# Attention over pairs of heads: key differences from the projection's bank, one normalising operation for both heads, output products of two pairs summed in PSUM

### Which function is being tuned?

```python
def attn(y, Wq, bq, Wk, bk, Wv, bv, Wo, bo):            # H = 16, D_K = D_V = 64
    q = (einsum('bnd,ed->bne', y, Wq) + bq).reshape(b_s, n, H, D_K).transpose(0, 2, 1, 3)
    k = ...; v = ...                                     # likewise
    att = softmax(einsum('bhqd,bhkd->bhqk', q, k) / 8, axis=-1)
    out = einsum('bhqk,bhkd->bhqd', att, v).transpose(0, 2, 1, 3).reshape(b_s, n, H * D_V)
    return einsum('bne,de->bnd', out, Wo) + bo
x = x + attn(layernorm(x), ...)
x = x + ffn(layernorm(x), ...)    # 2 shared experts, 16 routed ones with the top 4 gated
```

### What was edited?

The key differences read the first operand from the projection's PSUM bank, with the bias added in the same operation, rather than from `kt` in SBUF; the query projection, which writes the same bank, now waits for them. The reciprocals and the products of `normalise` cover both heads in one operation each, and the row of maxima (`max_row`) comes before the product. The output products of two pairs are added up in one PSUM bank by six matmuls in a row, and `add_wo` and `out_proj` run for pairs 1, 3, ..., 13, 14, 15; `oT_hi` and `oT_lo` have two buffers.

```diff
@@ -29,7 +29,7 @@
 
 MAX_AT = {0: (1, 2), 2: (1, 3), 4: (2, 0), 6: (2, 1)}
 ACT_AT = dict(gate_row=0, k_in=3, w_hi=0, q_hi=7, v_hi=11, o_hi=12, rexp=1, ln=3, ln_hi=0)
-DVE_AT = dict(acc=0, rden0=6, k_step=4, k_lo=14, norm0=7, q_lo=8, v=11, rden1=7, norm1=8, row=8, o_lo=12, gates0=2,
+DVE_AT = dict(acc=0, rden=6, k_step=4, k_lo=14, norm=8, q_lo=8, v=11, row=7, o_lo=12, gates0=2,
               gates1=3, gates2=4, gates3=10, gates4=11, x1=0, stats0=1, stats1=2, stats2=6, ln=0,
               ln_lo=0, diff=0, bias=0, gate_lo=2)
 
@@ -146,8 +146,8 @@
         p_lo = sb("p_lo", [P, 2, NB, N], BF16)
         rden = sb("rden", [P, 2, NB], F32)
         o_sb = sb("o_sb", [P, NB, P], F32)
-        oT_hi = sb("oT_hi", [P, N], BF16)
-        oT_lo = sb("oT_lo", [P, N], BF16)
+        oT_hi = sb("oT_hi", [P, 2, N], BF16)
+        oT_lo = sb("oT_lo", [P, 2, N], BF16)
         sel = sb("sel", [P, RC, P], BF16)
         warm = sb("warm", [P, N], BF16)
         a_lo = sb("a_lo", [P, 3, N], BF16)
@@ -218,6 +218,12 @@
 
         def row_place(x, h):
             return mrows[h * DH:h * DH + 1, x % 2, :].rearrange("o (t q) -> o t q", q=P)
+
+        def adds_up(x):
+            return x % 2 == 1 or x == X - 2
+
+        def sums(x):
+            return sum(adds_up(j) for j in range(x + 1))
 
         def max_steps(x):
             return {s: (x + dx, t) for s, (dx, t) in ({0: FIRST_MAX_AT, 1: SECOND_MAX_AT}.get(x, MAX_AT)).items() if x + dx < X}
@@ -372,9 +378,9 @@
 
             def o_hi(x):
                 act.wait_ge(S["oT"], x + 1)
-                if x > 0:
-                    act.wait_ge(S["wo"], x)
-                act.activation(oT_hi[:, :], ps_m[:, 0, :], ACT.Copy).then_inc(S["oTh_ok"], 1)
+                if x > 1:
+                    act.wait_ge(S["wo"], x // 2)
+                act.activation(oT_hi[:, x % 2, :], ps_m[:, 0, :], ACT.Copy).then_inc(S["oTh_ok"], 1)
 
             def route_exp(b):
                 act.wait_ge(S["diff_ok"], b + 1)
@@ -551,8 +557,10 @@
 
             def key_steps(x):
                 dve.wait_ge(S["k_in"], x + 1)
-                nc.vector.tensor_tensor(blocks(x, NB, NB - 1), blocks(x, 0, NB - 1), blocks(x, 1, NB - 1),
-                                        ALU.subtract).then_inc(S["kstep_ok"], 1)
+                col = x % PAIRS + PAIRS
+                nc.vector.scalar_tensor_tensor(out=blocks(x, NB, NB - 1), in0=proj_bank(x, 0)[:, 0:(NB - 1) * P],
+                                               scalar=b_col[:, col:col + 1], in1=blocks(x, 1, NB - 1),
+                                               op0=ALU.add, op1=ALU.subtract).then_inc(S["kstep_ok"], 1)
 
             def keys_lo(x):
                 first = 0 if x == 0 else NB - 1
@@ -586,18 +594,17 @@
                 dve.wait_ge(S["smax0"], h * NB + t + 1)
                 nc.vector.tensor_reduce(mx0[:, h, t:t + 1], first_max_bank(h, t), AX.X, ALU.max).then_inc(S["max0_ok"], 1)
 
-            def normalise(e, part):
-                h = e % 2
-                o = ps_o[:, h, 0:NB * (DH + 1)].rearrange("p (t c) -> p t c", c=DH + 1)
+            def normalise(x, part):
+                o = ps_o[:, :, 0:NB * (DH + 1)].rearrange("p h (t c) -> p h t c", c=DH + 1)
                 if part == 0:
-                    dve.wait_ge(S["pv"], place_of(e // 2, h, NB - 1) + 1)
-                    nc.vector.reciprocal(rden[:, h, :], o[:, :, DH]).then_inc(S["rden_ok"], 1)
+                    dve.wait_ge(S["pv"], 8 * (x + 1))
+                    nc.vector.reciprocal(rden[:, :, :], o[:, :, :, DH]).then_inc(S["rden_ok"], 1)
                 else:
-                    dve.wait_ge(S["rden_ok"], e + 1)
-                    if e >= 2:
-                        dve.wait_ge(S["oT"], e // 2)
-                    nc.vector.tensor_tensor(o_sb[:, :, h * DH:(h + 1) * DH], o[:, :, 0:DH],
-                                            rden[:, h, :].unsqueeze(2).broadcast_to([P, NB, DH]), ALU.mult).then_inc(S["o_ok"], 1)
+                    dve.wait_ge(S["rden_ok"], x + 1)
+                    if x >= 1:
+                        dve.wait_ge(S["oT"], x)
+                    nc.vector.tensor_tensor(o_sb[:, :, :].rearrange("p t (h c) -> p h t c", c=DH), o[:, :, :, 0:DH],
+                                            rden[:, :, :].unsqueeze(3).broadcast_to([P, 2, NB, DH]), ALU.mult).then_inc(S["o_ok"], 1)
 
             def gate_lo(b):
                 dve.wait_ge(S["gTh_ok"], b + 1)
@@ -606,7 +613,7 @@
 
             def o_lo(x):
                 dve.wait_ge(S["oTh_ok"], x + 1)
-                nc.vector.tensor_tensor(oT_lo[:, :], ps_m[:, 0, :], oT_hi[:, :], ALU.subtract).then_inc(S["oTl_ok"], 1)
+                nc.vector.tensor_tensor(oT_lo[:, x % 2, :], ps_m[:, 0, :], oT_hi[:, x % 2, :], ALU.subtract).then_inc(S["oTl_ok"], 1)
 
 
             def output_bias():
@@ -616,8 +623,8 @@
 
             def add_wo(x):
                 dst = x1T[:, x // PAIRS, :]
-                dve.wait_ge(S["wo"], x + 1)
-                if x == 0:
+                dve.wait_ge(S["wo"], sums(x))
+                if x == 1:
                     dve.wait_ge(S["x1T_in"], 16)
                 if x % PAIRS == BIAS_WITH:
                     dve.wait_ge(S["b_out_ok"], 1)
@@ -661,12 +668,12 @@
                         row_max(*max_steps(x)[s])
                     if x == 0 and at in DVE_FIRST_V:
                         v_lo(0, DVE_FIRST_V[at])
-                    if at == place["rden0"] and x > 0:
-                        normalise(2 * x - 2, 0)
-                    if at == place["acc"] and x > 1:
+                    if at == place["rden"] and x > 0:
+                        normalise(x - 1, 0)
+                    if at == place["acc"] and x > 1 and adds_up(x - 2):
                         add_wo(x - 2)
-                    if at == place["norm0"] and x > 0:
-                        normalise(2 * x - 2, 1)
+                    if at == place["norm"] and x > 0:
+                        normalise(x - 1, 1)
                     if at == place["k_step"] and x + 2 < X:
                         if x == 0:
                             dve.wait_ge(S["klo_ok"], 2)
@@ -679,12 +686,8 @@
                         keys_lo(x + 2)
                     if at == place["v"] and g + 1 < VG:
                         v_lo(g + 1, x % 4)
-                    if at == place["rden1"] and x > 0:
-                        normalise(2 * x - 1, 0)
                     if at == place["row"] and x + 1 < X:
                         max_row(x + 1)
-                    if at == place["norm1"] and x > 0:
-                        normalise(2 * x - 1, 1)
                     if at == place["o_lo"] and x > 0:
                         o_lo(x - 1)
                     if x == BIAS_PAIR + 1 and at == place["bias"]:
@@ -740,8 +743,7 @@
                     nc.vector.tensor_tensor(o_st[:, b, cols], ps_z[:, b, cols], x1T[:, b, cols], ALU.add).then_inc(S["out_ok"], 1)
 
             for part in range(2):
-                for h in range(2):
-                    normalise(2 * LAST + h, part)
+                normalise(LAST, part)
             for k in range(K_ALL):
                 activate(k)
                 if k == 0:
@@ -841,7 +843,7 @@
                 h8 += hv
                 if kc == 0:
                     if x > 0:
-                        pe.wait_ge(S["o_ok"], 2 * (x - 1) + hv + 1)
+                        pe.wait_ge(S["o_ok"], x)
                     pe.wait_ge(S["vlo_ok"], (g + 1) * NB)
                 pe.wait_ge(*p_lo_ready(n))
                 for t in range(NB):
@@ -905,11 +907,14 @@
                 ins.then_inc(S["oT"], 1)
 
             def out_proj(x):
-                c = AT[("o", x % PAIRS)]
-                wait_weights(c)
-
                 pe.wait_ge(S["oTl_ok"], x + 1)
-                three(ps_m[:, 0, :], w_hi[:, c, :], w_lo[:, c, :], oT_hi[:, :], oT_lo[:, :]).then_inc(S["wo"], 1)
+                first = x if x == 0 or adds_up(x - 1) else x - 1
+                for j in range(first, x + 1):
+                    c = AT[("o", j % PAIRS)]
+                    wait_weights(c)
+                    ins = three(ps_m[:, 0, :], w_hi[:, c, :], w_lo[:, c, :], oT_hi[:, j % 2, :], oT_lo[:, j % 2, :],
+                                start=j == first, stop=j == x)
+                ins.then_inc(S["wo"], 1)
 
 
             def weigh_bias():
@@ -922,7 +927,7 @@
                 ins.then_inc(S["b_turned"], 1)
 
             def turn_x1(b):
-                pe.wait_ge(S["acc_ok"], (b + 1) * PAIRS)
+                pe.wait_ge(S["acc_ok"], sums((b + 1) * PAIRS - 1))
                 for t in range(NB):
                     ins = tr(ps_m[:, 1, t * P:(t + 1) * P], x1T[:, b, t * P:(t + 1) * P], ident[:, :])
                 ins.then_inc(S["x1_turned"], 1)
@@ -1017,12 +1022,12 @@
                         pv_chunk(8 * x + s - 4)
                     if at == place["proj_k"] and x + 2 < X:
                         if x > 1:
-                            pe.wait_ge(S["acc_ok"], x - 1)
```

(13 more changed lines are left out.)

### What does the profiler show before the change?

One profiled execution on the slowest core, in us unless ns is written; L12 is line 12 of the kernel. 1 busy time (PEld: TensorE's weight loads), 2 busy tenths in 40 slices (PEclk: granted clock), 3 DMA queues, 4 the chain that ended last, 5 costly groups with the idle time before them and its releaser, 6 DMA issues.

```text
span 242.0 us, 6469 instructions; the slowest of 8 cores (240.1 to 242.0 us)
## 1 busy us (share of the span) xinstructions
PE 223.5 (92%) x2605; PEld 120.2 (50%) x2605; DVE 196.3 (81%) x356; ACT 139.8 (58%) x251; POOL 178.1 (74%) x179
## 2 busy tenths in 40 slices
PE   8899998999999999999999989999979987899794
PEld 3333445555555555555555545555545655344341
DVE  4599488999999899999989999999999445457453
ACT  3755465668766565666666456756553665249330
POOL 4388456989988788879789998777867783185471
PEclk9999999999999999999999999999999999799998
DMA  6920000110101000000000000000000000000011
GB/s 124 264 91 3 10 36 8 43 41 5 46 0 46 3 22 3 3 1 4 0 3 3 0 3 3 0 3 3 1 4 3 0 3 0 3 0 0 0 46 45
DMA packets 4349, 5.31 MB, mean 22 GB/s; under 512 B 864, under 2 KB 2528, under 8 KB 4320
## 3 DMA queue, kind: packets, MB, share of 16 engines
q1 hardware_dynamic: 3760, 4.75, 7.2%
q10 hardware_dynamic: 560, 0.15, 0.3%
HBM read 4.35 MB, written 0.52 MB: 20 GB/s over the span
## 4 chain that ended last, share of the span: by engine, by line
PE 54%; DVE 24%; issue 8%; ACT 8%; DMA 3%; SPq 1%; DVEq 0%; ACTq 0%
PE ps_s L861 12%; DVE mx L577 7%; PE ps_o L853 4%; DVE kt L554 4%; PE ps_o L854 4%; PE ps_o L855 3%; DMA w<-w 3%; DVE q_lo L565 3%; PE ps_m L904 3%; ACT p L434 3%; PE ps_z L822 3%; PE ps_m L782 2%; PE ps_m L813 2%; ACT kt L361 2%; PE ps_m L786 2%
## 5 line engine op out<-in xcount | busy, mean ns | idle before, releaser
L326 POOL TENSOR_TENSOR p_lo<-p 128x512 bf16<-128x512 f32 x126 | 134.5, 1087 | 33.2 <-ACT p L434 32.6
L434 ACT ACTIVATE p<-ps_s 128x512 f32<-128x512 f32 x128 | 70.1, 594 | 61.8 <-PE ps_s L861 36.9
L577 DVE TENSOR_REDUCE mx<-ps_z 128x2 f32<-128x1024 f32 x60 | 73.0, 1216 | 4.2 <-PE ps_z L822 3.4
L853 PE MATMUL ps_o<-vt,p 128*128 128x65 bf16 x512 | 57.2, 193 | 0.2 <-DVE vt L571 0.2
L854 PE MATMUL ps_o<-vt,p 128*128 128x64 bf16 x512 | 57.2, 195 | 0.0
L855 PE MATMUL ps_o<-vt,p_lo 128*128 128x65 bf16 x512 | 56.8, 192 | 0.0
L853 PEld LDWEIGHTS ps_o<-vt,p 128*128 128x128 bf16 x512 | 47.7, 97 | 17.5 <-issue 7.3
L854 PEld LDWEIGHTS ps_o<-vt,p 128*128 128x128 bf16 x512 | 47.7, 97 | 6.7
L855 PEld LDWEIGHTS ps_o<-vt,p_lo 128*128 128x128 bf16 x512 | 47.9, 99 | 0.0
L861 PE MATMUL ps_s<-q_hi,kt 64*128 64x512 bf16 x128 | 26.5, 387 | 0.8 <-ACT p L434 0.7
L861 PE MATMUL ps_s<-q_hi,k_lo 64*128 64x512 bf16 x128 | 25.8, 376 | 0.0
(11 more groups left out here) (170 smaller groups left out, 388.7 us busy)
## 6 DMA issues: line engine op xcount, KB each, us to landing
w<-w SPq DMA_DIRECT2D x12, 256.0 KB, 4.8
x1T<-yT SPq DMA_DIRECT2D x1, 512.0 KB, 9.3
outT<-o_st SPq DMA_DIRECT2D x4, 128.0 KB, 1.9
mrows<-mrow SPq DMA_DIRECT2D x30, 1.0 KB
y_tok<-y SPq DMA_DIRECT2D x1, 256.0 KB, 9.6
y_tok<-y SPq DMA_DIRECT2D x1, 128.0 KB, 2.6
y_tok<-y ACTq DMA_DIRECT2D x1, 128.0 KB, 3.0
w<-w SPq DMA_DIRECT2D x1, 128.0 KB, 2.1
```

Of the source, the lines that this page charges most:

```text
L326: nc.gpsimd.tensor_tensor(p_lo[:, h, kc, :], p32[:, h, kc, :], p_hi(h, kc), ALU.subtract).then_inc(S["plo_ok"], 1)
L434: act.activation(p32[:, h, kc, :], ps_s[:, s % 2, :], ACT.Exp, scale=SCALE).then_inc(S["exp_ok"], 1)
L577: nc.vector.tensor_reduce(mx[:, x % 2, :, t], ps_z[:, :, :], AX.X, ALU.max).then_inc(S["max_ok"], 1)
L853: mm(d, ph, vh, start=(kc == 0 and t == 0), stop=False, skip_group_check=True)
```

### What were the times without the change?

| | |
|---|---|
| time, median of 3 runs | 244.11 us |
| the profiled execution | 244.06 us, span of its slowest core 242.0 us |
| TensorE (PE) busy | 223.5 us, 92% of the span |
| VectorE (DVE) busy | 196.3 us, 81% |
| ScalarE (ACT) busy | 139.8 us, 58% |
| GpSimd (POOL) busy | 178.1 us, 74% |
| chain that ended last | PE 54%, DVE 24%, issue 8%, ACT 8%, DMA 3% |

### What happened to the run time?

Run time went down by 1.2%.

The changed kernel took 241.44 us (median of 4 runs, 241.2 to 241.6); the kernel before, run beside it, 244.6 us. The ratio is 0.9883, with a 95% interval of 0.9849 to 0.9917: 1.2% faster, a third of the 9 us that were forecast, and above the range of 230 to 240.5 us. One of the four runs of the kernel before was a slow one of 257.6 us, which the median of 244.6 us takes in and the ratio leaves out; the other three took 244.11, 244.11 and 245.09 us.

A forecast was written before the change was run, and what follows sets the result against it. VectorE and TensorE were taken to set the attention stage's pace together. Of 1.19 us VectorE loses per pair, about 0.65 us was taken as real, 9 us over 14 pairs, giving 235 us, between 230 and 240.5 us.

The forecast's parts named there:

- the term that booked 0.65 us of VectorE's relief for every pair as real: Attention stage: about 0.65 us of the 1.19 us VectorE loses per pair shortens the kernel, 9 us over 14 pairs.
- VectorE and TensorE set the pace together: Attention stage: both engines pace a pair of about 11.3 us; VectorE is busy 10.60 us, TensorE looks equally full.
- TensorE waits 6.5 us for the row of maxima and 3.5 us for the residual add: TensorE's total waits for VectorE: 6.5 us before the value projection, 3.5 us before the next key projection.
- VectorE loses 1.19 us per pair: VectorE work removed per pair: differences 0.56 us, residual add 0.34, reciprocal 0.16, product 0.13; together 1.19 us.
- The same gain for all 14 pairs: Attention stage: about 0.65 us gained per pair, taken over 14 pairs to give 9 us.
- the strongest to the other side: Query projection stands behind late differences after a 1.2 us maximum, doubled output products delay 0.65 us; ends near 245 us.
- the wait for the output product of both heads: Cost named against the gain: a pair's first output product waits for both heads; no separate size given.
- The row of maxima comes earlier and the wait on the residual add comes in every second pair: Row of maxima precedes normalising product and query remainder; residual-add wait only every second pair, with TensorE's work the same.
- The ends do not change: Kernel's stretches outside the attention pairs: claimed to stay as they were, no gain or loss.

The follow-up runs named there:

- the normalising part alone: Kernel before with only the joint reciprocal and product for both heads, and the row of maxima ahead of the product; 244.19 us, ratio 1.0017.
- every kernel of the table: Kernel before (244.6 us), changed kernel (241.44), its three parts each alone, and the changed kernel with fewer matmuls (234.2), half maxima (236.18) or one pair's SBUF differences (240.59).

### Why was the prediction wrong?

The kernel runs through 16 pairs of heads (counted from 0 here), each with matmuls on TensorE and about 15 operations on VectorE. The forecast was 235 us, from 230 to 240.5 us; the kernel took 241.44 us, 1.2% less than before. The step that failed is the term that booked 0.65 us of VectorE's relief for every pair as real: it measured 0.43 us in the undisturbed middle, 0.18 us a pair from pair 9 to 15, and a loss from pair 1 to 3. The main cause: in this kernel TensorE's own work nearly fills the time of a pair, so that VectorE's relief could only take out the small rest of TensorE's waits for it. In the undisturbed middle of the attention stage a pair took 11.28 us before and 10.85 us after, a gain of 0.43 us. There, freeing VectorE of another 2.1 us a pair (row maxima over half of the keys) gained 0.09 us a pair more, while taking 1.0 us of matmuls a pair out of the changed kernel gained 0.5 us a pair and brought the whole from 241.44 to 234.2 us; of the rest, 0.34 us a pair went into longer waits for VectorE and 0.13 us into waits for the exponential. So the two engines lie close behind each other, and neither can give much alone.

Point by point:

- **VectorE and TensorE set the pace together.** This held, but I did not put a number on TensorE's side. From the starts in the trace, a matmul of 512 columns occupies 0.215 us, one of 64 or 65 columns 0.03 us, a turn (a transpose by matmul) 0.117 us, and the two heads' 64-row matmuls run side by side. One pair has 96 small matmuls (2.9 us), 17 pairs of 64-row matmuls (3.7 us), 12 of 128 rows (2.6 us) and 5 turns (0.6 us): an estimate of 9.8 us of 11.28. That leaves 1.5 us for everything. Of it 0.8 us goes to the eight changes a pair between 64-row and 128-row matmuls, 0.09 to 0.10 us each, which are the same before and after the change, and about 0.6 us were waits for VectorE. 1.0 us is still there after the change: the 0.8 us, 0.09 us ahead of the turned maxima, which is VectorE's and goes with half row maxima, and 0.09 us ahead of the scores, for the exponential.
- **TensorE waits 6.5 us for the row of maxima and 3.5 us for the residual add.** The numbers are those of weight loads, which run ahead of the matmuls, and I read them as TensorE standing still. Of one such wait of 0.62 us only 0.18 us were lost to the matmuls. Worked out from the matmuls' starts in the middle of the stage, VectorE cost TensorE 0.19 us a pair ahead of the value projection, 0.14 us ahead of the key projection and 0.28 us ahead of the turned maxima, a wait that the forecast left out. The change took away the first two and 0.19 us of the third, 0.52 us in all, and added 0.09 us ahead of the scores; that is the 0.43 us that came. The new wait of the query projection for the differences cost nothing there: its first matmul follows as closely as it did before.
- **VectorE loses 1.19 us per pair.** It lost 1.10 us. The differences took 610 ns, not 530 ns; the rest was right within 0.03 us.
- **0.65 us of the 1.19 is real, over 14 pairs 9 us.** This is the term that failed. It was taken as a little over half of VectorE's relief, without a count of what TensorE could give back. It measured 0.43 us in the undisturbed part, 0.47 us a pair from pair 3 to 9 (68.8 to 65.9 us), and 0.18 us a pair from pair 9 to 15 (67.9 to 66.8 us). Together those twelve pairs gave 3.9 us.
- **The same gain for all 14 pairs.** From pair 1 to 3 the changed kernel is 1.4 us slower (24.0 to 25.4 us), which left 2.6 us of the span (median of the cores, 240.7 to 238.1 us). Half of the 1.4 us is the way that I had named as the strongest to the other side, the query projection standing behind differences that VectorE reaches late after a maximum: with one pair's differences taken from SBUF again, the step came back from 13.19 to 12.50 us and the median span from 238.1 to 237.2 us. I had seen it as something that happens in all pairs or in none; it cost most in the first stretches, where the row maxima have other places, and in the middle of the stage the chain of waits runs through TensorE without a stop ahead of the query projection.
- **The reciprocal waits for both heads.** I named the wait for the output product of both heads, but not that the joint reciprocal stands ahead of a row maximum in the second pair and holds it up: that maximum started 3.96 us behind the one ahead of it instead of 2.68 us, 0.59 us of it by the reciprocal (3.27 us with the normalising part alone). The normalising part alone lost 0.8 us from pair 1 to 3 and came out at 244.19 us, no gain, though it gained 0.18 us a pair in the middle.
- **The row of maxima comes earlier and the wait on the residual add comes in every second pair.** Both happened: the weight loads' waits for the row of maxima fell from 6.5 to 0.5 us, those for the add from 3.5 to 0.4 us. In their place came 5.9 us of weight loads' waits for the differences, which the matmuls in the middle of the stage did not feel. A pair with no output products took 10.28 us and one with two 11.40 us, so the doubled products do lengthen their pair, and the other pair pays it back.
- **The ends do not change.** Right: 47.2 us both before and after, from the last pair's first exponential to the end.

Of the three parts, only the differences alone are faster by themselves beyond the interval (242.72 us, ratio 0.9945); the normalising part (1.0017) and the added output products (1.0004) are not. In the middle their gains add up (0.19 + 0.18 + 0.08 us for 0.43 us), but not because each ends waits of its own. By the matmuls' starts the differences alone took 0.19 us a pair off the wait ahead of the turned maxima. The normalising part alone took 0.17 us off the same wait and 0.19 us off the one for the row of maxima, and lost 0.17 us ahead of the key projection, to the residual add; the added output products alone took 0.14 us off that last wait and lost 0.09 us ahead of the scores. From pair 1 to 2 the changes of the step add up too; from pair 2 to 3 they do not (1.0, 0.3 and 1.6 us lost alone, 0.6 us together), and this was not taken apart further. Nor was it settled why the six pairs from 9 to 15 gained only 0.18 us each. The run with half row maxima took another 2.6 us off there, so VectorE, with the layer norm and the routing on it, still sets part of the pace in that stretch.

### What carries over to other kernels?

Before a gain is booked on one of two engines that run full side by side, count the other's own work for one period from the spacing of its starts (its busy share is no measure): the gain cannot be more than period less that work, less the waits that have other causes. Here the count leaves 1.5 us of 11.28; 0.8 us of it were losses between kinds of matmul, about 0.6 us waits for VectorE, and 0.43 us came. A weight load's idle time overstates what the matmuls lost (0.62 us for 0.18 us). When a reader is moved onto a shared PSUM bank, or two waits are merged into one, look at each stretch with another order of places: in the second pair the query projection's new wait for the differences cost 0.7 us, more than one pair's gain.

### What did the runs show of the hardware?

The differences of 384 elements with both operands in SBUF took between 535 and 1424 ns (median 1262 ns); with one operand in PSUM they took 0.58 to 0.62 us each time. The remainder of the keys (`k_lo`), which still has both operands in SBUF, ran from 0.68 to 1.34 us in the same traces, while GpSimd's remainders of the exponentials, which read SBUF too, run for most of that time. The Trainium skill, "SBUF — State Buffer", section "SBUF: two separate sides", has VectorE instructions with two SBUF inputs and GpSimd share one pair of ports that is held for a whole instruction; the spread of the one form and its absence in the other agree with that. `k_lo`, which the change moves in time but does not touch, was 92 ns longer on average. That was not the price of the 477 ns gained on the differences: with the differences alone it took 900 ns (904 ns before), with the normalising part alone 1007 ns and with the added output products alone 974 ns. What it met there was not looked into.

The chain that ended last, of the changed kernel, in order of time (start us, us, what), around a change from 64-row matmuls (`ps_z`) to 128-row ones (`ps_m`):

```profile
112.32 0.22 PE ps_z L824 x2
112.54 0.32 PE ps_m L784
112.86 0.22 PE ps_m L785
113.08 0.22 PE ps_m L788
```

The first 128-row matmul of 512 columns after a 64-row pair has 0.32 us in the chain, the ones behind it 0.22 us. The change back costs about as much; the changed kernel's core 2, start us, us, instruction:

```profile
92.33 0.20 PE L856 MATMUL ps_o<-vt,p 128*128 128x64 bf16 x1
92.36 0.19 PE L857 MATMUL ps_o<-vt,p_lo 128*128 128x65 bf16 x1
92.48 0.39 PE L863 MATMUL ps_s<-q_hi,kt 64*128 64x512 bf16 x2
```

The scores start 0.12 us behind the last matmul of 65 columns, where another of its own kind would start 0.03 us behind it. Over pairs 6 to 8 this distance is at least 0.12 us, and that of the change to 128 rows at least 0.32 us, in every kernel of the table and on every core. With four changes one way and four the other in a pair, that is an estimate of 0.8 us a pair in which TensorE neither works nor waits for another engine. The Trainium skill, "TensorEngine Tiling (Array Packing)", section "Key Properties", says that a change of the tiling mode drains the engine; the 0.10 us each way agrees with it, though no run here isolated it.
